# Layer-norm statistics of the front and of the output on ScalarE instead of VectorE, in a state-space and expert sandwich

**Profiler page.** The page is one execution under the profiler, slowest core; times in us unless marked ns, Lnnn a source line. Parts: engine busy times, 40 slices in busy tenths (PEclk is TensorE's granted clock), DMA queues, the critical chain, the costliest instruction groups (busy, mean ns, idle before and its releaser), DMA issues.

```text
span 2733.1 us, 35478 instructions
## 1 busy us (share of the span) xinstructions
PE 2233.0 (82%) x9268; PEld 1316.2 (48%) x9268; DVE 2470.7 (90%) x3315; ACT 1718.4 (63%) x3353; POOL 1638.1 (60%) x1083
## 2 busy tenths in 40 slices
PE   5666788888888888888888888888888888888798
PEld 2434355454544545454454545445454554545454
DVE  1699999999999999999999999999999999999951
ACT  3554675858567584766758476675847667584544
POOL 0667575757657575665757566575756757575610
PEclk9766899999999999999899998999999999999998
DMA  5011100101001010110101010010101001010100
GB/s 123 24 43 31 42 25 28 51 28 51 29 20 55 28 52 24 51 32 21 56 26 53 24 51 29 24 55 24 55 25 51 28 24 55 24 47 28 35 1 16
DMA packets 83410, 101.81 MB, mean 37 GB/s; under 512 B 23481, under 2 KB 49873, under 8 KB 83169
## 3 DMA queue, kind: packets, MB, share of 16 engines
q1 hardware_dynamic: 83168, 99.06, 12.2%
HBM read 90.13 MB, written 8.91 MB: 36 GB/s over the span
## 4 chain that ended last, share of the span: by engine, by line
DVE 37%; issue 27%; PE 14%; POOL 11%; ACT 5%; DVEq 1%; POOLq 0%; ACTq 0%
DVE h L1252 13%; DVE yT L1268 11%; PE bank L709 9%; POOL bx L680 7%; PE stateT L878 3%; DVE xs L1127 3%; DVE prod L1227 2%; ACT decay L1084 2%; ACT cum_sb L1049 2%; DVE res L1148 1%; DVE yT L1265 1%; POOL x_back L646 1%; DVE xs L1142 1%; PE bank L853 1%; DVE st L1107 1%
## 5 line engine op out<-in xcount | busy, mean ns | idle before, releaser
L680 POOL TENSOR_TENSOR bx<-dx,B_rows 128x1024 f32<-128x1024 f32 x512 | 1219.5, 2389 | 495.6 <-DVE h L1252 468.7
L1252 DVE TENSOR_TENSOR_SCAN h<-decay,bx 128x512 f32<-128x512 f32 x1024 | 1238.3, 1209 | 75.8 <-ACT decay L1084 52.0
L1084 ACT ACTIVATE decay<-delta,decay_rate 128x512 f32<-128x512 f32 x1024 | 706.8, 693 | 656.6 <-DVE h L1252 631.6
L878 PE MATMUL stateT<-ident,h 128*128 128x128 f32 x4096 | 683.6, 298 | 322.0 <-DVE h L1252 175.8
L878 PEld LDWEIGHTS stateT<-ident,h 128*128 128x128 f32 x4096 | 499.0, 150 | 725.5 <-issue 353.4
L1268 DVE SCALAR_TENSOR_TENSOR yT<-stateT,C_tok,yT 128x512 f32<-128x512 f32 x960 | 696.0, 725 | 16.3 <-PE stateT L878 16.0
L709 PE MATMUL bank<-q_to_expert,xnT 128*128 128x512 f32 x512 | 267.3, 649 | 12.5 <-ACT dx L988 12.4
L709 PE MATMUL bank<-k_to_expert,cumT 128*128 128x512 f32 x512 | 266.7, 647 | 9.3 <-DVE prod L1227 9.2
L709 PE MATMUL bank<-hT,w_in_sb 128*128 128x512 f32 x512 | 245.7, 610 | 18.1 <-DVE xs L1127 17.2
L1049 ACT ACTIVATE cum_sb<-bank,gate 128x64 f32<-128x64 f32 x1024 | 222.8, 329 | 39.4 <-PE bank L709 28.3
L853 PE MATMUL bank<-expert_to_out,prodT 128*128 128x256 f32 x1024 | 242.1, 379 | 0.4 <-ACT prodT L1059 0.4
(11 more groups left out here) (161 smaller groups left out, 2493.1 us busy)
## 6 DMA issues: line engine op xcount, KB each, us to landing
B_rows<-B_scratch SPq DMA_DIRECT2D x256, 256.0 KB, 3.2
x_front<-in_L_attn_x SPq DMA_DIRECT2D x16, 512.0 KB, 4.5
x_back<-in_L_attn_x SPq DMA_DIRECT2D x16, 512.0 KB, 5.1
out<-x_back SPq DMA_DIRECT2D x16, 512.0 KB, 3.3
w_in_sb<-in_L_attn_w_in SPq DMA_DIRECT2D x1, 1024.0 KB, 5.7
h<-in_L_ffn_V_fwd SPq DMA_DIRECT2D x2, 256.0 KB
h<-in_L_ffn_W_inv_exp SPq DMA_DIRECT2D x2, 256.0 KB
h<-in_L_ffn_W_fwd SPq DMA_DIRECT2D x2, 256.0 KB
```

The source lines that it names most:

```text
L680: pool.tensor_tensor(bx[use % BX_RING][:, :, :], dx[q.parity][:, 2 * half:2 * half + 2, :], row, ALU.mult).then_inc(s_bx.step(f"{n},{half} ...
L878: last = pe.transpose(stateT[j % 2][:, c * P:(c + 1) * P], h[n % 2][:, c, j * P:(j + 1) * P], ident[:, :])
L1084: act.activation(decay[c % 2][:, :], delta[q.parity][:, c, :], ACT.Exp, scale=decay_rate[:, c, n:n + 1]).then_inc(s_exp.step(f"{n},{c}"), 1)
L1252: dve.tensor_tensor_scan(h[n % 2][:, c, :], decay[c % 2][:, :], bx[(2 * n + c // 2) % BX_RING][:, c % 2, :], 0.0, ALU.mult, ALU.add).then_ ...
```

**Starting point.**

| | before |
|---|---|
| time, median of 3 runs | 2735.68 us (2731.32 to 2737.05) |
| span of the profiled execution | 2733.1 us |
| VectorE (DVE) busy | 2470.7 us, 90% |
| TensorE (PE) busy | 2233.0 us, 82% |
| ScalarE (ACT) busy | 1718.4 us, 63% |
| GpSimd (POOL) busy | 1638.1 us, 60% |
| first, last scan instruction starts | 96.4 us, 2610.9 us |

**Computes.**

```python
x = L0_attn_x                                     # (16, 512, 256)
x = x + layernorm(attn(layernorm(x), ...))        # front: outer norm, then rms norm in attn
x = x + layernorm(ffn(layernorm(x), ...))         # output: norm of the experts' result

def layernorm(x, eps=1e-05):
    m, v = mean(x), var(x)                        # over the 256 features
    return (x - m) / sqrt(v + eps)

# attn: h = rms_norm(x) * norm_scale; xs, res = split(h @ w_in)
#       xs = silu(causal conv(xs)); delta, B, C from xs
#       state scan: h[t] = exp(delta*A) * h[t-1] + delta*xs*B, 16 states per channel
#       y = sum over states of h*C; out = (y + xs*D) * silu(res); x + out @ w_out
# ffn:  two branches of 8 experts: xV * cumsum(yW), gated by a softmax router, summed, @ W_O
```

**Modification.** The means and variances of the front's layer norm (`x_front`) and of the output's (`o_rows`) are no longer made by VectorE's `bn_stats` and `bn_aggr`. ScalarE sums by `accum_out`: for the front one pass of `Identity` for the sum and one of `Square` for the sum of squared differences; for the output the sum comes with the eviction that was there, and one pass of `Square` is added. GpSimd applies the factors. Each pass is four instructions of 128 x 256 a batch. The two norms between (`st`, `st1` of B) stay on VectorE. Many beats of the timetable are moved by a few. `front_sum` writes its unused products to `hT`, `out_square` to `prodT`.

```diff
-    ("F", "st", "dve"): (7,),
-    ("F", "ag", "dve"): (8,),
-    ("F", "rs", "pool"): (15,),
+    ("F", "sum", "act"): (0,),
+    ("F", "sq", "act"): (11,),
+    ("F", "rs", "pool"): (19,),
     ("F", "h", "act"): (17,),
-    ("F", "hT", "pe"): (17, 26),
+    ("F", "hT", "pe"): (18, 31),
...
-    ("L", "st", "dve"): (454,),
-    ("L", "ag", "dve"): (462,),
+    ("L", "sq", "act"): (459,),
     ("L", "rs", "pool"): (473,),
-    ("L", "t", "act"): (468,),
+    ("L", "t", "act"): (470,),
...
             def front_rstd(b, k, use):
-                pool.wait_ge(f_dve.sem, f_dve.done(b, "ag3"))
+                pool.wait_ge(f_act.sem, f_act.done(b, "sq3"))
...
+            def front_sum(b, k, use):
+                act.wait_ge(xf_in, b.count(16, 16))
+                if b.turn is not None or b.const > 0:
+                    act.wait_ge(B_out, b.count(16, 0))
+                for j in range(TB):
+                    act.activation(hT[:, j // 2, j % 2 * D:(j % 2 + 1) * D], x_front[:, j, :], ACT.Identity,
+                                   accum_out=sum_f[:, j:j + 1]).then_inc(f_act.step(f"sm{j}"), 1)
+
+            def front_square(b, k, use):
+                act.wait_ge(f_act.sem, f_act.done(b, "sm3"))
+                for j in range(TB):
+                    act.activation(hT[:, j // 2, j % 2 * D:(j % 2 + 1) * D], x_front[:, j, :], ACT.Square, scale=-1.0 * D, bias=sum_f[:, j:j + 1],
+                                   accum_out=var_f[:, j:j + 1]).then_inc(f_act.step(f"sq{j}"), 1)
+
+            def out_square(b, k, use):
+                act.wait_ge(l_act.sem, l_act.done(b, "out3"))
+                for j in range(TB):
+                    act.activation(flat(prodT[:, 2 * j:2 * j + 2, :]), o_rows[:, j, :], ACT.Square, scale=-1.0 * D, bias=sum_o[:, j:j + 1],
+                                   accum_out=var_o[:, j:j + 1]).then_inc(l_act.step(f"sq{j}"), 1)
...
-                act.activation(o_rows[:, j, :], use.bank[:, 0:D], ACT.Copy).then_inc(l_act.step(f"out{j}"), 1)
+                act.activation(o_rows[:, j, :], use.bank[:, 0:D], ACT.Identity, accum_out=sum_o[:, j:j + 1]).then_inc(l_act.step(f"out{j}"), 1)
...
-            def front_stats(b, k, use):
-                dve.wait_ge(xf_in, b.count(16, 16))
-                stats(f_dve, x_front, st_f, "st")
-
-            def front_aggregate(b, k, use):
-                aggregate(f_dve, b, st_f, mv_f, "st", "ag")
...
             def keep_task(b, k, use):
+                dve.wait_ge(f_pool.sem, f_pool.done(b, "r1"))
                 dve.tensor_copy(r_keep[:, :], r_x0[b.parity][:, :]).then_inc(b_dve.step("keep"), 1)
...
-            def out_stats(b, k, use):
-                dve.wait_ge(l_act.sem, l_act.done(b, "out3"))
-                stats(l_dve, o_rows, st_o, "st")
-
-            def out_aggregate(b, k, use):
-                aggregate(l_dve, b, st_o, mv_o, "st", "ag")
```

More of the change, by code:

```diff
@@ L87 @@
 TIMETABLE = {
-    ("B", "keep", "dve"): (255,),
-    ("F", "st", "dve"): (7,),
-    ("F", "ag", "dve"): (8,),
-    ("F", "rs", "pool"): (15,),
+    ("B", "keep", "dve"): (254,),
+    ("F", "sum", "act"): (0,),
+    ("F", "sq", "act"): (11,),
+    ("F", "rs", "pool"): (19,),
     ("F", "h", "act"): (17,),
-    ("F", "hT", "pe"): (17, 26),
-    ("F", "hT", "act"): (28, 31),
-    ("F", "x", "sp"): (86,),
+    ("F", "hT", "pe"): (18, 31),
+    ("F", "hT", "act"): (28, 33),
+    ("F", "x", "sp"): (85,),
     ("F", "xs", "pe"): (32, 35, 37, 40),
-    ("F", "xs", "act"): (34, 36, 40, 43),
+    ("F", "xs", "act"): (34, 36, 38, 43),
     ("F", "cvA", "dve"): (35, 37, 38, 42),
@@ L105 @@
     ("F", "proj", "act"): (79,),
-    ("F", "B", "sp"): (72,),
+    ("F", "B", "sp"): (74,),
     ("F", "Ct", "pe"): (94,),
-    ("F", "Ct", "act"): (102,),
+    ("F", "Ct", "act"): (99,),
     ("F", "dt", "pe"): (82, 89, 100, 108),
@@ L112 @@
     ("F", "ln", "act"): (92, 96, 107, 119),
-    ("F", "w", "pool"): (101, 105, 117, 126),
+    ("F", "w", "pool"): (99, 103, 115, 124),
     ("F", "w2", "pool"): (101, 109, 121, 126),
@@ L118 @@
     ("B", "u", "dve"): (263, 264, 264, 268),
-    ("B", "o", "dve"): (268, 270, 271, 271),
+    ("B", "o", "dve"): (263, 268, 269, 269),
     ("B", "wo", "pe"): (274, 278, 282, 287),
-    ("B", "r", "dve"): (283, 283, 287, 289),
-    ("B", "st", "dve"): (293,),
+    ("B", "r", "dve"): (283, 283, 287, 290),
+    ("B", "st", "dve"): (294,),
     ("B", "ag", "dve"): (295,),
-    ("B", "rb", "pool"): (300,),
-    ("B", "t", "act"): (302,),
+    ("B", "rb", "pool"): (305,),
+    ("B", "t", "act"): (299,),
     ("B", "x1", "dve"): (301,),
     ("B", "st1", "dve"): (302,),
[L128 to L135, removed]
+    ("B", "ag1", "dve"): (305,),
+    ("B", "rb1", "pool"): (310,),
+    ("B", "xn", "act"): (311,),
+    ("B", "xnT", "pe"): (312, 319),
+    ("B", "xnT", "act"): (316, 320),
+    ("B", "cum", "dve"): (324, 324),
+    ("B", "rt", "pe"): (324, 324, 327, 333),
+    ("B", "rt", "act"): (331, 332, 332, 336),
     ("B", "gelu", "act"): (338,),
@@ L143 @@
     ("B", "ex", "act"): (348,),
-    ("B", "sm", "dve"): (349,),
-    ("B", "sn", "dve"): (351,),
+    ("B", "sm", "dve"): (348,),
+    ("B", "sn", "dve"): (349,),
     ("B", "rc", "dve"): (352,),
@@ L148 @@
     ("B", "gT", "pe"): (371,),
-    ("B", "gT", "act"): (376,),
+    ("B", "gT", "act"): (371,),
     ("L", "cum", "pe"): (348, 354, 363, 374, 386, 390, 398, 428),
     ("L", "xv", "pe"): (351, 358, 367, 378, 394, 423, 426, 431),
-    ("L", "cum", "act"): (357, 360, 368, 379, 391, 392, 408, 432),
[1 row of a table removed]
+    ("L", "cum", "act"): (357, 359, 368, 379, 391, 392, 408, 432),
[1 row of a table added]
     ("L", "pt", "pe"): (364, 371, 383, 385, 399, 430, 433, 439),
[1 row of a table removed]
[1 row of a table added]
     ("L", "out", "pe"): (373, 381, 393, 398, 431, 434, 439, 443),
-    ("L", "out", "act"): (382, 401, 440, 445),
-    ("L", "st", "dve"): (454,),
-    ("L", "ag", "dve"): (462,),
+    ("L", "out", "act"): (384, 403, 442, 447),
+    ("L", "sq", "act"): (459,),
     ("L", "rs", "pool"): (473,),
-    ("L", "t", "act"): (468,),
+    ("L", "t", "act"): (470,),
     ("F", "dx", "pool"): (105, 113, 126, 127),
-    ("L", "x", "pool"): (477, 477),
-    ("L", "store", "sp"): (466,),
+    ("L", "x", "pool"): (476, 477),
+    ("L", "store", "sp"): (460,),
 }
@@ L258, in program @@
         minus_one = sb("minus_one", P, TB)
+        minus_256th = sb("minus_256th", P, TB)
         one = sb("one", P, 1)
@@ L283, in program @@
         C_tok = [sb(f"C_tok{i}", P, TB, NS) for i in range(2)]
-        st_f, st_b, st_1, st_o = (sb(f"st_{n}", P, TB, 6) for n in "fb1o")
-        mv_f, mv_b, mv_1, mv_o = (sb(f"mv_{n}", P, TB, 2) for n in "fb1o")
+        st_b, st_1 = (sb(f"st_{n}", P, TB, 6) for n in "b1")
+        mv_b, mv_1 = (sb(f"mv_{n}", P, TB, 2) for n in "b1")
+        sum_f, var_f, sum_o, var_o = (sb(n, P, TB) for n in ("sum_f", "var_f", "sum_o", "var_o"))
         ve_f, ms_f, rs_f, r2_f = (sb(n, P, TB) for n in ("ve_f", "ms_f", "rs_f", "r2_f"))
@@ L307, in program @@
                                                        "Ct": ["Ct"], "dt": ["dt{}"]}))
-        f_act = Steps(sem("f_act"), steps_of("act", "F", {"h": numbered("h"), "hT": ["hT{}"], "xs": ["cv{}"], "res": ["res{}"], "silu": ["silux", "silur"],
+        f_act = Steps(sem("f_act"), steps_of("act", "F", {"sum": numbered("sm"), "sq": numbered("sq"), "h": numbered("h"), "hT": ["hT{}"], "xs": ["cv{}"], "res": ["res{}"], "silu": ["silux", "silur"],
                                                           "proj": ["proj"], "Ct": ["Ct"], "dt": ["ab{}", "rl{}"], "ex": ["ex{}", "v{}"], "ln": ["ln{}", "u{}"]}))
-        f_dve = Steps(sem("f_dve"), steps_of("dve", "F", {"st": numbered("st"), "ag": numbered("ag"),
-                                                          "cvA": ["cvA{}"], "cvB": ["cvB{}"], "cvC": ["cvC{}"], "d1": ["d1{}"]}))
+        f_dve = Steps(sem("f_dve"), steps_of("dve", "F", {"cvA": ["cvA{}"], "cvB": ["cvB{}"], "cvC": ["cvC{}"], "d1": ["d1{}"]}))
         f_pool = Steps(sem("f_pool"), steps_of("pool", "F", {"rs": ["ve", "r1", "ms", "mr", "me", "r2", "rs", "ng", "nm"], "w": ["w{}"], "w2": ["w2{}"], "dx": ["dx{}"]}))
@@ L326, in program @@
         l_pe = Steps(sem("l_pe"), steps_of("pe", "L", {"cum": ["cum{}"], "xv": ["xv{}"], "pt": ["pt{}"], "out": ["out{}"]}))
-        l_act = Steps(sem("l_act"), steps_of("act", "L", {"cum": ["cum{}"], "pt": ["pt{}"], "out": ["out{}"], "t": numbered("t")}))
-        l_dve = Steps(sem("l_dve"), steps_of("dve", "L", {"pr": ["pr{}"], "st": numbered("st"), "ag": numbered("ag")}))
+        l_act = Steps(sem("l_act"), steps_of("act", "L", {"cum": ["cum{}"], "pt": ["pt{}"], "out": ["out{}"], "sq": numbered("sq"), "t": numbered("t")}))
+        l_dve = Steps(sem("l_dve"), steps_of("dve", "L", {"pr": ["pr{}"]}))
         l_pool = Steps(sem("l_pool"), ["ve", "rs", "ng", "nm", "x0", "x1"])
@@ L589, in prologue @@
                 link(pool.memset(minus_one[:, :], -1.0))
```

(39 more changed lines are left out.)

**Outcome.** Run time went down by 2.2%.

| | before | after |
|---|---|---|
| time, median of 4 runs | 2735.01 us | 2675.10 us (2668.57 to 2676.26) |
| ratio to before | | 0.978, 95% interval 0.9766 to 0.9794 |
| span of the profiled execution | 2733.1 us | 2672.8 us |
| VectorE busy | 2470.7 us | 2333.0 us |
| ScalarE busy | 1718.4 us | 1802.7 us |

The kernel is 60 us faster. The last row says where: the first scan starts 1 us later, the last one 60.3 us earlier, and from there to the end both take 122 us. So the gain lies in the periods. VectorE lost 137.7 us of busy time, far more than the 55.5 us of statistics that were taken from it.

The account below looks back on a forecast made before the run. The prediction took VectorE to bound the scans, busy 156.38 of 160 us a period. It summed 2735.7 - 50 + 18 + 2 = 2705 us, took 2704 us as likeliest, and gave 2684 to 2728 us as the range.

Parts of the forecast that it names:

- the moved beats I take as neutral: Timetable entries moved along with the statistics: claimed to neither gain nor cost time, so no term in the sum.
- 29 x 1.73 = 50 us come off the bounding engine: VectorE in the scans: 29 of 32 statistics blocks, 1.73 us each, counted as 50 us gained.
- 0.4 us lost for each block added to ScalarE: VectorE's decay waits: about 0.4 us per long ScalarE block, three more blocks over 15 periods, 18 us.
- 1 us at each end: Last batch's chain, four squares replacing four `bn_stats`: about 1 us more; another 1 us in the first front.
- The added cost: Scan periods: added ScalarE blocks delay decays, costing VectorE 18 us; ScalarE work grows about 6.2 plus 2 us a period.
- the 2 us put down for it: ScalarE's accumulated outputs: perhaps 2 us a period of added work, an estimate without a row.
- 50 - 18 - 2 = 30 us: Whole kernel: 50 us off VectorE, less 18 us of decay delay and 2 us at the ends.
- the way to a slower kernel: Accumulating ScalarE blocks over 3 us beside others cost VectorE 45 x 1.3 = 59 us: 2746 us; chance of slower 0.07.

**Why the prediction was wrong.**

The prediction was 2704 us, 2684 to 2728; measured were 2675.1 us. The direction was right, and the gain was 60 us where 32 were forecast.

**The step that failed: "the moved beats I take as neutral".** They are the larger part. With the statistics moved and 26 other entries of the timetable left at their old beats, the kernel took 2714.4 us; with those beats new and the statistics left on VectorE, 2706.7 us; with both, 2675.1 us. The statistics bring 22 us and the beats another 39 on top.

**What the beats do, the main cause.** VectorE's copy and its two-input instructions with both inputs in SBUF wait where GpSimd's product `bx`, 2.35 us long, is already running; the profile books the wait as their busy time. A copy of 4 elements took 1.90 us beside GpSimd and 0.15 us otherwise. This stretch (the time above the shortest instance of each such instruction) summed to 122 us before and 29 us after. With the new statistics and only five entries new, those for `r_keep`, `res`, the softmax sum and its scaling, and GpSimd's subtraction ahead of `delta`, the kernel took 2682.5 us, 32 of the 39 us, and the stretch was 47 us; with the 21 others new instead it took 2725.4 us and the stretch was back at 115 us (`res` 82.3 us instead of the 48.8 us of the kernel after). The Trainium skill, SBUF — State Buffer, section "Who interferes with whom", states the rule: "A DVE instruction with two SBUF inputs contends with a GpSimd instruction that reads SBUF". It also names `copy` among the instructions that can take the port pair shared by the two engines, and says that whichever issues first has the pair for its whole length. This case's traces agree. The 31 products into `res` issued while GpSimd ran had a median of 1807 ns and the 33 others 677 ns; the copy, with its one input, waited likewise. It holds for `scalar_tensor_tensor` too: with the stretched instructions rewritten in that form the kernel took 2739.8 us and `res` 82.4 us.

The rows for this stood in the trace of the kernel before. `r_keep`, 128x4, at 1248 ns, and `total`, 128x8, at 1589 ns, beside a reciprocal of the same 128x8 at 172 ns, could have been read as waits, and then the moved beats of the copy and of the products into `res` as a point of the new timetable.

**Stretch is not paid in full.** 93 us of it went and some 39 us came of the beats. With the four products into `res` put back, 31 us of stretch returned and the time rose by 14 us; with the copy put back, 18 us returned and the time rose by about 6 us, which the intervals do not separate from nothing. The rest had filled time in which VectorE would have waited for something else: its idle time went from 5.9 to 10.9 us a period. A moved beat also changes when the work behind it can start, and these runs do not separate that from the stretch.

**TensorE's clock is not where the gain came from.** The granted clock, as a mean over the span, was 0.926 in the profiled execution before and 0.944 after. But of the waits of VectorE listed for each trace those for TensorE were only 12.6 us before (200 to 2560 us) and 43.7 us after (200 to 2500 us), so a faster TensorE had little to give and its waits did not fall.

**"29 x 1.73 = 50 us come off the bounding engine": the work went, but not all of the time.** The output's `bn_stats` ran while ScalarE was at its Silu and table load and the next decay was not to be had. Without it VectorE waited 1.53 instead of 0.23 us there, and that beat took 3.38 us in either kernel. With the output's statistics alone moved the kernel was 12.7 us faster, but nearly all of that came from another beat: ScalarE's centring had been moved two beats later and no longer stood ahead of a decay, which shortened that beat by 0.71 us, where the whole period shortened by 0.73. The front's block is then worth 22 - 13 = 9 us, by difference. By the prediction's own terms (1.73 us a block gained, 0.4 us lost for each block added to ScalarE, 1 us at each end) the output's was worth about 17 us and the front's about 13.

**The added cost was sized well.** VectorE's waits for decays from 200 us to some 50 us before the last scan rose from 45.6 to 58.0 us, 12 us against the 18 forecast; with the statistics alone moved they rose from 38.4 to 55.3 us, 17 us, between 566 and 2450 us. ScalarE's busy time rose by 84 us, 5.3 us a batch, where I had put 8: an accumulator is read in about 0.2 us, but the read overlaps the end of its own pass and the start of the next. No row had given the 2 us put down for it. The last scan was followed by 122 us in both kernels, so the 1 us for the end did not show; the first scan started 1.1 us later, as forecast. The stated 50 - 18 - 2 = 30 us (its terms as printed add up to 2706 us rather than 2705) against the 22 us of the statistics alone is a small miss; the way to a slower kernel, blocks of over 3 us that cost VectorE 1.3 us each, did not come about.

**What stays open.** Of the 32 us of the five entries, putting back the products into `res` and putting back the copy cost about 14 and 6 us; to which of the five the other 12 us belong was not tried. Nor is it shown why the kernel with the 21 other entries took 11 us more than with the statistics alone, or why its eight executions scattered over 20 us. The two quickest (2711.5 and 2713.7 us) had a granted clock of 0.940 and 0.939, the six others (2722.2 to 2731.5 us) 0.927 to 0.933; the only trace is of one of the six.

**What to carry to other kernels.**

Before pricing a move on a bounding engine, divide its busy time by size: an instruction that takes far longer than its elements ask for, or whose durations fall into two groups, may be waiting, and then its place against the other engine matters more than its work. Work taken out of a place where the engine would wait anyway gains little or nothing; look at what ends the beat, not at who is busy in it. A change that comes with a new schedule is two changes, and one kernel with each half is the first thing to run.

**What the runs showed of the hardware that was not expected.**

VectorE's scan is not stretched, though it is the instruction that runs most beside GpSimd: 1209 ns at the median, 1227 at most of 1024 scans in the kernel before, 294 of which lay wholly inside one running `bx`; and `bx` kept its 2.36 us at the median.

```profile
L1252 DVE TENSOR_TENSOR_SCAN h<-decay,bx 128x512 f32<-128x512 f32 x1024 | 1238.3, 1209 | 75.8 <-ACT decay L1084 52.0 <-POOL bx L680 22.9 <-issue 0.8
```

The reason to be seen in the kernel is that `bx` lies in SBUF but `decay` in PSUM (`decay = [psum(f"decay{i}") for i in range(2)]`). So the scan has one input in SBUF, like the products into `yT` and `prod`, which were not stretched either (723 and 674 ns at the median beside GpSimd). This agrees with the sentence of the Trainium skill quoted above (SBUF — State Buffer, "Who interferes with whom"), which is about two SBUF inputs. What the scan would take with its decay in SBUF, no run shows.

The wait goes both ways, unevenly: in the kernel before a product into `res`, which needs 0.66 us, took up to 2.2 us beside GpSimd, while the `bx` behind one such product was held 0.4 us by it (two of them took 5.12 us in place of 4.7).

A pass of ScalarE with an accumulated output took no more of the engine than the centring pass without one. This is the timeline of ScalarE in the kernel after:

```profile
1477.11 0.40 ACT L926 ACTIVATE hT<-x_front 128x256 f32<-128x256 f32 x1
1477.42 0.18 ACT L926 ACTIVATION_READ_ACCUMULATOR hT<-x_front 128x1 f32 x1
1477.51 0.40 ACT L926 ACTIVATE hT<-x_front 128x256 f32<-128x256 f32 x1
```

One pass with its read begins every 0.40 us, and in the same trace the square passes, which read a bias from SBUF, begin every 0.49 us. The centring block without accumulation needed 2.06 us for four in the kernel before, 0.51 us each, with a scale and a bias read from SBUF.
